# Causal attention and a top-2 expert layer on one core: float32r scores in row halves, mask on TensorE, expert tiles in two groups

### What does this kernel compute?

```python
q, k = rope(x @ Wq), rope(x @ Wk); v = x @ Wv          # 16 heads of 8
scores = where(causal, q @ k.T / sqrt(8), -inf)
x = layernorm(x + (softmax(scores) @ v) @ Wo)
g = softmax(x @ Wr); top2_w, top2_idx = top_k(g, 2)    # 8 experts
top2_w = top2_w / sum(top2_w)
hid = relu(x @ W1[e]); expert_out = hid @ W2[e]        # 128 -> 512 -> 128
x = layernorm(x + sum(expert_out[top2_idx] * top2_w))
```

### What was edited?

Queries and keys are split into two float32 parts, the upper by clearing 12 bits, and read as float32r: a score is a matmul over 64 rows, and two heads sit in the two halves of TensorE's rows. M items are cut at 512 keys and hold two or four heads. The causal mask of M and E items is added on TensorE by small bfloat16 matmuls, and POOL's triangle goes. The maximum is split on VectorE before its transpose. Parts of the norm and the ranks run on POOL in batches 0 to 2. The loop over batches is written out. Expert tiles form two groups, 55 tiles for batches 0 to 2 and 23 for batch 3; the end of batch 3 and the final sums of batches 0 to 2 are spread among the tiles. Each expert output has its token row added, so that the final sum is doubled as a whole, with four times epsilon in the norm.

```diff
-SHIFT_AT = 96
+TILE_ROWS = 64
+PRODUCT_ROWS = 4 * DK
+SHIFT_AT = 62
+SCORE_ROWS = SHIFT_AT + 2
+HIGH_BITS = 0xFFFFF000
...
+
+    spans = [(i, 0, P * (i + 1)) for i in range(4)] + [(i, 1, P * (i - 3)) for i in range(4, 8)]
+    spans += [(i, 0, 512) for i in range(4, 8)]
     out = []
-    for i in range(8):
-        if i < 2:
-            out.append((0, i, (0, 1, 2, 3)))
-        elif i < 4:
-            out += [(0, i, (0, 1)), (0, i, (2, 3))]
-        else:
-            out += [(1, i, (h,)) for h in range(G)]
+    for i, part, keys in spans:
+        whole = keys <= 256
+        out += [(i // 4, i, part, keys, heads) for heads in ([(0, 1, 2, 3)] if whole else [(0, 1), (2, 3)])]
     return out
 
...
+LN_STEPS, CHOICE_STEPS, RANK_STEPS, SPLIT_STEPS, TABLE_STEPS = 7, 22, 16, 3, 25
+N_EXPERTS = 8
+NORM_ON_DVE = (0, 1, 3, 4)
+GROUP_TILES = [2 * 24 + N_EXPERTS - 1, 2 * 8 + N_EXPERTS - 1]
+ALL_TILES = sum(GROUP_TILES)
+LOADS_AHEAD = 10
...
+def beside_tiles(one):
+
+
+
+    z = lambda b, *ms: [("Z", 0, b, m) for m in ms]
+    chain = {0: [("N", 0, NG - 1, 1)], 2: [one("AT")], 4: [one("O", 0)], 5: [one("O", 1)], 6: [one("L", 0), one("L", 1)],
+             7: [one("L", 2), one("LS")], 9: [one("L", 3)], 10: [one("L", 4), one("LP")], 12: [one("L", 5)], 13: [one("L", 6)],
+             14: [one("XT")], 16: [one("LG", 0)], 17: [one("LG", 1)], 23: [one("CT")]}
+    choice = {18 + i: [one("R", m) for m in range(max(0, 5 * i - 2), min(5 * i + 3, CHOICE_STEPS))] for i in range(5)}
+    rank = {24 + i: [one("K", 4 * i + j) for j in range(4)] for i in range(4)}
+    table = {28 + i: [("B", 0, 1, m) for m in range(4 * i, min(4 * i + 4, TABLE_STEPS))] for i in range(7)}
+    scatter = {28 + t: [one("S", t)] for t in range(16)}
+    load = {k: [("LD", 0, 0, k + LOADS_AHEAD)] for k in range(ALL_TILES - LOADS_AHEAD)}
+    sums = {57: z(0, 0), 60: z(1, 0), 62: z(0, 1), 63: z(0, 2, 3) + z(2, 0), 64: z(0, 4, 5), 65: z(1, 1), 66: z(0, 6, 7, 8),
+            67: z(1, 2, 3), 68: z(0, 9, 10), 69: z(1, 4, 5), 70: z(2, 1), 71: z(1, 6, 7, 8), 72: z(2, 2, 3), 73: z(1, 9, 10),
+            74: z(2, 4, 5), 75: z(2, 6, 7, 8), 76: z(2, 9, 10)}
+    return merge(chain, choice, rank, table, {35: [("BT", 0, 1, 0)]}, scatter, load, sums)
...
+def steps_of_tail():
+
...
+    beside, end = beside_tiles(one), []
+    for k in range(ALL_TILES + 2):
+        end += [("T", 0, 0, k)] + beside.get(k, [])
+    halves = [("Z", half, 3, 0) for half in range(2)] + [("Z", half, 3, m) for half in range(2) for m in range(1, 6)]
+    end += halves + [("Z", half, 3, m) for half in range(2) for m in range(6, 11)]
+    n += (SLOTS - 1 - n) % SLOTS
+    out = []
+    for step in end:
+        out.append((*step, n))
+        n += SLOTS if step[0] in IN_SLOT else 0
+    return steps + out, len(steps)
...
-            with eng.Fori(0, B - 1) as b:
+            for b in range(B - 1):
                 do(b, body)
             do(B - 1, tail)
...
         def split_step(eng, ops, bb, which, m):
 
 
-            if m:
-                eng.wait_ge(split_chain, 5 * (2 * bb + which) + m)
+            if m or not which or bb:
+                eng.wait_ge(split_chain, SPLIT_STEPS * (2 * bb + 1 - which) + m)
             if m == 0:
                 ops.tensor_tensor(rope, tcos[:, :], tsin[:, :], ALU.add).then_inc(split_chain, 1)
-            elif m == 2:
-                ops.tensor_tensor(rest[:, :], rope, parts[:, which, 0, :], ALU.subtract).then_inc(split_chain, 1)
+            elif m == 1:
+                ops.tensor_scalar(parts[:, which, 0, :].bitcast(U32), rope.bitcast(U32), HIGH_BITS, None,
+                                  ALU.bitwise_and).then_inc(split_chain, 1)
             else:
-                ops.tensor_tensor(parts[:, which, 2, :], rest[:, :], parts[:, which, 1, :], ALU.subtract
+                ops.tensor_tensor(parts[:, which, 1, :], rope, parts[:, which, 0, :], ALU.subtract
                                   ).then_inc(split_chain, 1)
 
...
             def load_stack(bb, g):
...
+                sp.wait_ge(parts_out, PART_STORES * (bb + 1))
+                for a in range(2):
+                    heads = q_dram[bb, G * g:G * g + G].rearrange("(j a) n d s -> a (n d) j s", a=2)[a]
+                    for r in range(2):
+                        rows = slice(TILE_ROWS * a + 2 * DK * r, TILE_ROWS * a + 2 * DK * (r + 1))
+                        for half in range(2):
+                            sp.dma_start(stq[g][rows, half, :, :], heads[:, :, 512 * half:512 * half + 512]
+                                         ).then_inc(stack_in[g], 16)
+                    sp.dma_start(stk[g][TILE_ROWS * a:TILE_ROWS * a + PRODUCT_ROWS, :, :],
+                                 k_dram[bb, G * g:G * g + G].rearrange("(j a) n d s -> a (n d) j s", a=2)[a]
+                                 ).then_inc(stack_in[g], 16)
+
+            def shift_rows(b, n, g, half):
+
+                s, used = slot_of(b, n)
+                sp.wait_ge(left[s], used + 1)
+                for a in range(2):
+                    row = TILE_ROWS * a + SHIFT_AT
+                    sp.dma_start(stq[g][row:row + 2, half, :, :],
+                                 mrow[16 * a:16 * a + 16, half, :]).then_inc(mrow_in[half], 16)
+
+            for i in range(2):
+                for t in range(BLANKS):
+
+                    if i == 0 and t == 0:
+                        sp.wait_ge(consts, N_CONSTS)
...
-                if first == 0 and DIAGONAL[PV_LAST[n]]:
-                    pe.wait_ge(masked, sum(DIAGONAL) * u + sum(DIAGONAL[:PV_LAST[n] + 1]))
...
                         if steps is before and g == 0:
                             pe.wait_ge(consts, N_CONSTS)
-                    keys = P * (i + 1)
+                    diag = part == i // 4
                     for h in heads:
-                        for c in range(0, keys, 512):
-                            w = min(512, keys - c)
-                            bank, col = (c // 512, 0) if len(heads) == 1 else place(heads, h, keys)
-                            diag = c + w == keys
-                            mm = nc.tensor.matmul(ps[:, bank, col:col + w], stq[g][0:SHIFT_AT, half, h, P * (i % 4):P * (i % 4) + P],
-                                                  stk[g][0:SHIFT_AT, h, c:c + w], start=True, stop=not diag,
-                                                  skip_group_check=True)
-                            if diag:
-                                mm = nc.tensor.matmul(ps[:, bank, col + w - P:col + w], identb[:, :], maskb[:, :],
-                                                      start=False, stop=True, skip_group_check=True)
+                        a, j = h % 2, h // 2
+                        bank, col = place(heads, h, keys)
+                        rows = slice(TILE_ROWS * a, TILE_ROWS * a + SHIFT_AT)
+                        mm = nc.tensor.matmul(ps[:, bank, col:col + keys], stq[g][rows, half, j, P * (i % 4):P * (i % 4) + P].bitcast(F32R),
+                                              stk[g][rows, j, 512 * part:512 * part + keys].bitcast(F32R),
+                                              start=col == 0, stop=not diag, skip_group_check=True)
+                    if diag:
+
+                        pairs = len(heads) // 2
+                        for k in range(2):
+                            after = TILE_ROWS * k
+                            for a in range(2):
+                                rows = slice(TILE_ROWS * a, TILE_ROWS * a + TILE_ROWS)
+                                on = ps[:, a, 0:pairs * keys].rearrange("p (j k) -> p j k", j=pairs)
+                                mm = nc.tensor.matmul(on[:, :, keys - P + after:keys], pickb[rows, k, :],
+                                                      maskb[rows, k, after:].unsqueeze(1).to_broadcast([TILE_ROWS, pairs, P - after]),
+                                                      start=False, stop=k == 1, skip_group_check=True)
...
+                        pe.wait_ge(mrow_in[half], 32 * (NG * (b + db) + g + 1))
                     w = width(half, j)
                     for h in heads:
                         bank, col = place(heads, h, w)
-                        mm = nc.tensor.matmul(ps[:, bank, col:col + w], stk[g][:, h, P * j:P * j + P],
-                                              stq[g][:, half, h, 512 - w:512],
-                                              start=True, stop=True, skip_group_check=True)
+                        rows = slice(TILE_ROWS * (h % 2), TILE_ROWS * (h % 2) + SCORE_ROWS)
+                        mm = nc.tensor.matmul(ps[:, bank, col:col + w], stk[g][rows, h // 2, P * j:P * j + P].bitcast(F32R),
+                                              stq[g][rows, half, h // 2, 512 - w:512].bitcast(F32R),
+                                              start=col == 0, stop=not DIAGONAL[m], skip_group_check=True)
+                    if DIAGONAL[m]:
+
+                        pairs = len(heads) // 2
+                        for k in range(2):
```

(186 more changed lines are left out.)

787 lines of the change are left out of this document (326 added, 461 removed).

### Where does the old version spend its time?

The page is one execution under the profiler, slowest core; times in us unless marked ns, Lnnn a source line. Parts: engine busy times, 40 slices in busy tenths (PEclk is TensorE's granted clock), DMA queues, the critical chain, the costliest instruction groups (busy, mean ns, idle before and its releaser), DMA issues. The chain is left out here.

```text
span 988.2 us, 18887 instructions
## 1 busy us (share of the span) xinstructions
PE 741.6 (75%) x6096; PEld 413.6 (42%) x6097; DVE 558.7 (57%) x883; ACT 443.1 (45%) x542; POOL 367.7 (37%) x540
## 2 busy tenths in 40 slices
PE   5048998969878797988969798898972059999900
PEld 3023434334433343443334334333322059999900
DVE  4657775637777463777846387776604412222247
ACT  1103554725545263554526455554660036666600
POOL 6002215422327352132636213256211525555544
PEclk9559999979999897999989799999996569999955
DMA  7570000342201025220101622003000112222152
GB/s 245 141 136 3 1 2 1 100 84 50 50 2 40 8 69 115 49 50 1 34 13 33 150 50 50 1 24 108 2 1 1 60 44 73 69 70 69 59 178 85
DMA packets 57710, 57.31 MB, mean 58 GB/s; under 512 B 9392, under 2 KB 43696, under 8 KB 57648
## 3 DMA queue, kind: packets, MB, share of 16 engines
q1 hardware_dynamic: 53296, 47.43, 19.3%
q0 software_dynamic: 4352, 8.99, 2.5%
HBM read 35.47 MB, written 20.53 MB: 57 GB/s over the span
## 5 line engine op out<-in xcount | busy, mean ns | idle before, releaser
L709 ACT ACTIVATE probs<-slot 128x1024 f32<-128x1024 f32 (+1 forms) x320 | 298.7, 939 | 352.0 <-PE slot L617 350.9
L791 DVE TENSOR_REDUCE negm<-slot 128x1 f32<-128x640 f32 (+6 forms) x352 | 354.8, 1027 | 155.8 <-PE slot L604 154.9
L1086 POOL TENSOR_SCALAR_AFFINE_SELECT probs<-probs 128x256 f32<-128x256 f32 (+1 forms) x192 | 93.6, 489 | 324.6 <-ACT probs L709 324.0
L554 PE MATMUL opsum<-probs,vaug 128*32 128x256 f32 (+3 forms) x2304 | 187.1, 398 | 12.3 <-POOL probs L1086 11.3
L600 PE MATMUL slot<-w2s,stq 96*128 96x512 bf16 (+3 forms) x384 | 102.1, 349 | 54.8 <-issue 26.1
L617 PE MATMUL slot<-stq,w2s 128*128 128x512 bf16 (+3 forms) x384 | 92.4, 337 | 30.4 <-DVE negm L791 14.6
L604 PE MATMUL slot<-maskb,identb 128*128 128x128 bf16 x512 | 111.9, 232 | 0.0
L600 PE MATMUL slot<-stk,stq 96*128 96x512 bf16 (+3 forms) x384 | 97.9, 334 | 16.4 <-issue 6.5
L1317 POOL DMA_INDIRECT y_rows<-y,xin x72 | 68.6, 953 | 81.7 <-DVE y L1279 81.4
L617 PE MATMUL slot<-stq,stk 128*128 128x512 bf16 (+3 forms) x384 | 92.0, 336 | 5.2 <-ACT probs L709 2.8
L1279 DVE TENSOR_SCALAR y<-slot,xin 128x128 f32<-128x128 f32 x72 | 25.2, 350 | 95.6 <-PE slot L1229 95.6
(11 more groups left out here) (165 smaller groups left out, 702.5 us busy)
## 6 DMA issues: line engine op xcount, KB each, us to landing
stq<-q_dram SPq DMA_DIRECT2D x96, 96.0 KB
k_dram<-parts SPq DMA_DIRECT2D x20, 256.0 KB, 3.0
xin<-x_rows SPq DMA_DIRECT2D x72, 65.0 KB
w2s<-k_dram SPq DMA_DIRECT2D x24, 192.0 KB
stk<-k_dram SPq DMA_DIRECT2D x24, 192.0 KB
yk<-y_rows SPq DMA_DIRECT2D x8, 512.0 KB, 6.0
q_dram<-parts SPq DMA_DIRECT2D x12, 256.0 KB, 2.9
w1s<-in_L_ffn_W_dram SPq DMA_DIRECT2D x1, 2048.0 KB, 9.3
```

The costliest lines, as they stand in the source:

```text
L554: mm = nc.tensor.matmul(opsum[half][32 * h:32 * h + 32, 512 - w + first:512 - w + last], vaug[g][:, j, h, :], probs[k % RING][:, bank, col ...
L709: nc.scalar.activation(probs[m % RING][:, :, 0:wide], slot[s][:, :, 0:wide], ACT.Exp, scale=SCALE).then_inc(left[s], 1)
L791: nc.vector.tensor_reduce(dst, src, AX.X, ALU.max, negate=True).then_inc(left[s], 1)
L1086: nc.gpsimd.affine_select(out=v, in_=v, compare_op=ALU.is_ge, fill=0.0, base=0, pattern=pattern, channel_multiplier=-1).then_inc(masked, 1)
```

### How long did it take before?

| | |
|---|---|
| time, median of three runs | 992.46 us (991.24 to 995.18) |
| profiled execution, first to last instruction | 988.2 us |
| busy PE / DVE / ACT / POOL | 741.6 / 558.7 / 443.1 / 367.7 us |
| score matmuls, four groups (L600 twice, L617 twice) | 102.1, 97.9, 92.4, 92.0 us |
| products with V (L554) | 187.1 us, 2,304 records |
| exponentials (L709) | 298.7 us, 320 instructions |
| triangle on probabilities, POOL (L1086) | 93.6 us, 192 instructions |
| mean granted TensorE clock | 0.895 |

### What was predicted before the run?

The prediction had TensorE setting attention's pace before and VectorE as the next bound after; 992 less 120 in attention and 70 in the end is 802, called 800 us, with a range of 740 to 880.

### Faster or slower?

The kernel now needs 14.8% less time.

The changed kernel takes 843.43 us (median of four runs, 842.47 to 851.55) against 992.92 for the kernel before: a ratio of 0.852, with an interval of 0.848 to 0.856. Its profiled execution spans 841.8 us.

| stage | before | after | difference |
|---|---|---|---|
| up to the first exponential | 74.6 | 68.4 | -6.2 |
| attention, to the last product with V | 661.6 | 575.5 | -86.1 |
| the end | 252.0 | 197.9 | -54.1 |
| all | 988.2 | 841.8 | -146.4 |

What follows compares the result with a forecast made beforehand.

Steps and rivals of the forecast that it cites:

- about half of the 384 us goes: Attention's four score groups: float32r as fast as bfloat16, heads side by side, saves about half of 384 us, some 48 a batch.
- the rival by which it needs several passes: Attention's scores: float32r takes twice TensorE's time, attention grows some 100 us, kernel about 1,030 us; chance of slower 0.05.
- the next bound: Attention: VectorE, with roughly 115 us of work a batch, becomes the bound; 135 to 140 us a batch with gaps.
- The saving in attention: All of attention: about 32 us saved on each batch, 120 us in total.
- the gaps: Attention: idle time included in the expected 135 to 140 us a batch, beside VectorE's roughly 115 us of work.
- Masks on E items give part back: Attention: masks added to E items return part of the scores' saving; no separate size given.
- POOL's triangle leaves the path: Attention: the masking triangle on POOL no longer holds up the path; no separate size given.
- The shorter prologue: Ahead of attention: together with the written-out loop, taken to be worth nothing.
- The end gives back 70 us: After attention: about 65 and 30 us go, less 10 for more tiles and about 15 of stalls, leaving 70.
- six tiles: Expert tiles in the end: six more at 1.74 us each, costing 10 us.
- stalls: Among the expert tiles: about 15 us lost where the chain holds up engines working in order.
- The 1.74 us a tile: Expert tiles in the end: time for each, from 125 us for 72 tiles.

### Why the time fell by 149 us and not by 192

Attention gave 86.1 us, the end 54.1, and what lies ahead of attention 6.2. The largest cause that was tried is that two heads run side by side in the two halves of TensorE's rows. With the queries and keys in bfloat16 parts instead of float32r, and the heads and masks of each two-head item taken from one half, the kernel took 0.870 of the time before the change; with bfloat16 parts side by side it took 0.797 (790.94 us). That is 0.073 of 993, or 73 us, with some of it due to a lower clock (0.93 against 0.97 in attention). Against it stands float32r itself: attention takes 575.5 us with it and 535.6 with bfloat16 parts, so it costs 40 us. That leaves some 33 us, near the 36.6 by which TensorE's busy time in attention fell (567.1 to 530.5 us).

The rest of the gain in attention is time in which TensorE no longer waits: it was idle for 94.5 us there before, and for 45.0 after, 49.5 less. Its waits for stacks of keys fell from 22.2 to 6.1 us, those for POOL's triangle from 11.3 to nothing, and those for VectorE's maxima, their split included, from 27.3 to 21.0. These are read from the two traces; no run tried one of them alone. They don't come from side by side: with bfloat16 parts in one half TensorE was idle for 33.6 us.

The third cause is the end laid among the expert tiles: with its steps put back in order, the kernel took 879.76 instead of 843.43 us, 36 more.

Point by point:

- *"If float32r streams as fast as bfloat16 and two heads run side by side, about half of the 384 us goes."* This step missed. Float32r does stream as fast, 0.05 us for 128 columns with either type, so the rival by which it needs several passes and the kernel slows to 1,030 us is out. Side by side halves bfloat16: 0.22 us for two matmuls of 512 columns, against 0.44 with both in one half. But a float32r pair takes 0.34 to 0.35. Its weight loads last 188 ns against 94 with bfloat16, and they are the likely reason for the 0.12 us that the columns don't explain; the load was not tried apart from the type. The four score groups fell from 384 to 311 us, not to 192, and to 240 with bfloat16 parts. With bfloat16 parts the kernel took 790.94 us, close to the 800 that was predicted for a float32r without such a price, though 11.6 us of that came ahead of attention, where half the bytes are moved. The Trainium skill, page "TensorE: Matmul & The Clock Gate", section "Weight-path perf modes", says that the fast weight load needs a type other than FP32; the 188 against 94 ns agree with it. The page "TensorEngine Tiling (Array Packing)" of the Trainium skill, under "Key Properties", lets different tiles load weights and multiply in parallel, and 0.35 us in two halves against 0.58 in one agree with that.
- The prediction made VectorE the next bound, at 135 to 140 us a batch, from 170. This step missed. The 170 us were a stretch of the trace and not a batch: the same step of two batches in a row lay 177.5 us apart before, and lies 147.8 and 152.3 apart after. With the maxima taken over half of the keys, VectorE lost 151 us of work and attention only 18.8; with bfloat16 parts it lost 19.0. TensorE was busy for 530 of the 575.5 us and stayed the bound. The saving in attention was 86 us, not 120: the two batches between such steps gained 25 to 30 us each, near the 32 that were predicted, but the first, up to its step, gained 19.3 and the last 12.0.
- The prediction left the gaps as they were: 24 us a batch before (170 less 145.9), 20 to 25 on top of VectorE's 115 after. TensorE's idle time in a batch fell from 28.5 to 12 us. It named the wait for POOL's triangle; the shorter waits for stacks and for VectorE it had not counted.
- Masks on E items give part back, and POOL's triangle leaves the path. Both happened. A mask adds 0.07 to 0.10 us to an E item; on 192 items that is 13 to 19 us, an estimate. The masks on M items took 59.3 us of busy time, where they had taken 111.9. These were read from the traces, not tried alone.
- The shorter prologue was taken to be worth nothing. It was worth 6.2 us.
- The end gives back 70 us: 65 ahead of the tiles, 30 behind, less 10 for six tiles and 15 for stalls. The first two terms measured 64.2 and 28.6. The cost among the tiles was mis-sized: 38.7 instead of 25. With the steps in order, 78 tiles take 151.5 us, 12.1 more than 72 did. The 1.74 us a tile came from a stretch of 125 us that doesn't hold all of them: the 72 tiles take 139.4 us, 1.94 each. The work among the tiles adds the other 26.6. Of TensorE's idle time there, 12.7 us are waits for ScalarE's activation between the two matmuls of a tile; ahead of the two longest, of 3.0 us, ScalarE had itself waited for a step of a final sum on VectorE. Behind these two the granted clock was 0.56 for 3.85 us and 0.50 for 5.63 us, where over all the tiles it was 0.96.

The whole comes to -6.2 - 86.1 - 54.1, within the range of 740 to 880 us, by a path that missed two steps. That it lies within the range is in part luck: of the 49.5 us of waits that went, 11.3 were the triangle's, and the other 38 the prediction's sum doesn't hold; without them the time would have been about 881 us, an estimate.

### What carries over to other kernels?

In this kernel two matmuls with a contraction of up to 64 rows, in the two halves of the rows, took half the time of two in one half with bfloat16 (0.22 against 0.44 us for 512 columns) and 0.6 of it with float32r (0.35 against 0.58). This was worth more than halving VectorE's work beside it, 73 us against 19, as TensorE was the bound. The operand type decides what is left: once the columns are cheap, a slow weight load may stand out, so price the load together with the columns. Split a gain into the bounding engine's work and its idle time, before and after: here the larger part of what attention gained was idle time, which a sum of matmul times doesn't show. Work laid among the iterations of another stage gives back its own length, less what it holds up in the order of each engine; look for a step that waits for another engine ahead of one on the path.

### What was not expected of the hardware?

With float32r and the heads of a two-head item in one half of the rows, the granted clock over attention was 0.72, against 0.96 side by side. All four runs of that kernel had a low clock, 0.74 to 0.81 over the whole program, where the changed kernel had 0.92 to 0.93. In the stretch from 450 to 500 us it was 0.51, the level of 1.2 GHz, while TensorE was busy for all of the 50.00 us, with products with V and with score matmuls in one half at a time. There a product, an E item and an M item together took 3.0 us. From 210 to 250 us it was 0.96 with 38.55 of 40 us busy. The same edit with bfloat16 parts had 0.93. TensorE's busy share alone doesn't tell the two apart: the expert tiles before the change were busy for 139.01 of 139.40 us at 0.98. Why the clock stayed low was not tried, and it stays open. What it cost is not 259 us of side by side (834.1 less 575.5): with bfloat16 the same edit cost some 73.
